# First edges of a sorted list found by matmul, a subtraction given to GpSimd, and one matmul stage put a round earlier

### What is the reference?

```python
h   = relu(layernorm(x))
agg = segment_sum(h[src], dst)                       # 256 wide
h1  = relu(agg @ W_rel + b_rel + h @ W_root)         # 512 wide
i, f, g, o = split(h1 @ W_ih.T + b_ih + b_hh, 4)
x   = x + (sigmoid(o) * tanh(sigmoid(i) * tanh(g))) @ W_fc + b_fc
h   = relu(layernorm(x))
s, m, mean = segment sum, maximum and mean of edge_attr (96 wide) by dst
z   = relu(concat([h, s, m, mean, u0]) @ W1 + b1)    # 1024 wide
out = x + h + z @ W2 + b2
```

### What was edited?

The 400-edge blocks, their gathers and the counting on ScalarE go. The last edge of each 128-edge chunk is read by a DMA of single elements (`prev`, `ends`); for each of 13 blocks of 128 chunks VectorE makes a 0/1 table that says which node first falls in which chunk, TensorE multiplies it by the destinations of the chunks (`rawD`, with the chunk's number as a 129th column), and VectorE counts in the 128 destinations that were found. The low halves of `h` are made on GpSimd, with four buffers `hs` in place of two, and the norms are made after groups 2, 4, 6 and 7 in place of 4 and 7. The edges are found after the last norms. The first gather of edge attributes also waits for a memset of its buffer. In a round, the product with W2 (`stage_E`) stands at the end of the round that makes z, not at the place after the first W_ih products of the next. A slow path for other inputs (`redo`) is changed too and is left out here.

```diff
 # SP, ahead of the loads of x
-            sp.dma_start(erow_i, dst[0:E].rearrange("(b s) -> s b", s=SB)[SB - 1:SB, :],
+            ends = dst.rearrange("(k p) -> k p", p=P)[:, P - 1:P]
+            by_chunk = ends[0:(NCB - 1) * P, :].rearrange("(b c) o -> c (b o)", c=P)
+            sp.dma_start(prev[1:P, 0:NCB - 1].bitcast(i32), by_chunk[0:P - 1, :],
+                         allow_slow_non_contiguous=True).then_inc(l_e, 16)
...
 # POOL
-            for t in range(NT):
-                pool.wait_ge(coarse_ready, t + 1)
-                if t >= SLOTS:
-                    pool.wait_ge(fine_used, t - SLOTS + 1)
-                pool.indirect_dma_start(fine[t % SLOTS], None, drows,
...
+            for g in range(NG):
+                pool.wait_ge(ln_h, g + 1)
+                nc.gpsimd.tensor_tensor(hs[g % len(hs)][:, :, D:2 * D], hg[g % 3], hs[g % len(hs)][:, :, 0:D],
+                                        ALU.subtract).then_inc(ln_split, 1)
+
+            h_written(pool)
             pool.wait_ge(sidx_ready, 1)
...
                 if first(f):
                     pool.wait_ge(bidx, 2)
+                    pool.wait_ge(zeroed, 2)
...
 # ACT
-            for t in range(NT):
-                if t >= 3:
-                    act.wait_ge(coarse_done, t - 2)
-                last = nc.scalar.activation(cjunk[t % 3], ends, ACT.Sign, bias=nodeh[:, t:t + 1], scale=-1.0,
-                                            accum_out=blk[:, t:t + 1])
...
 # PE, prologue
+            pe.wait_ge(sidx_ready, 1)
+            for b in range(NCB):
+                pe.wait_ge(uniq_ready, b + 1)
+                rows_b = P if b < NCB - 1 else TAIL
+                for t in tiles_of(b):
+                    if b == blocks_of(t)[0] and t % 3 == 0 and t // 3 >= FB:
+                        pe.wait_ge(found_used, t // 3 - FB + 1)
+                    at = (t - 4 * b + 1) * P
+                    last = mm(found[t // 3 % FB][t % 3], uniq[b % 2][0:rows_b, at:at + P], rawD[0:rows_b, b, :],
+                              t % 3 == 0 and b == blocks_of(t)[0], last_of(t) and b == blocks_of(t)[-1])
+                last.then_inc(uniq_used, 1)
 # PE, a round
                 if B:
                     stage_B(i - 2, (0, 1))
-                if E_:
-                    stage_E(i - 3)
                 piece_of(0)
...
                 piece_of(3)
+                if B:
+                    stage_E(i - 2)
 # DVE, prologue
+            def chunk_of(b):
+                n = P if b < NCB - 1 else TAIL
+                if b >= 2:
+                    dve.wait_ge(uniq_used, b - 1)
+                u = uniq[b % 2][0:n, :]
+                pro(ts(u, colB[0:n, :], prev[0:n, b:b + 1], None, ALU.is_gt))
+                stt(u, colB[0:n, :], endr[0:n, b:b + 1], u, ALU.is_le, ALU.mult).then_inc(uniq_ready, 1)
+
+            def place(q):
+                n = min(3, NT - 3 * q)
+                dve.wait_ge(uniq_used, blocks_of(3 * q + n - 1)[-1] + 1)
+                for t in range(3 * q, 3 * q + n):
...
+                    ts(junk[t % len(junk)], found[q % FB][t % 3][:, 0:P], node[:, t:t + 1], 0.0, ALU.is_lt, ALU.add,
+                       accum_out=start[:, t:t + 1]).then_inc(below_done, 1)
+                dve.wait_ge(below_done, 3 * q + n)
+                for t in range(3 * q, 3 * q + n):
+                    last = stt(start[:, t:t + 1], found[q % FB][t % 3][:, P:P + 1], float(P), start[:, t:t + 1],
+                               ALU.mult, ALU.add)
+                last.then_inc(found_used, 1)
...
             for g in range(NG):
                 stats(g)
-                coarse_out(g)
                 if g == 1:
+                    norms(0, 2)
                     raw_tables()
-                if g == HALF - 1:
-                    norms(0, HALF)
-                if g >= 2:
-                    place(g - 2)
                 if g == 3:
+                    norms(2, 4)
                     tables()
-                if g >= NG - 2:
-                    low_half(g - (NG - 2))
...
+                if g == 5:
+                    norms(4, 6)
+            norms(6, 7)
+            edges_of_blocks()
+            placed = 0
+            for b in range(NCB):
+                chunk_of(b)
+                while 3 * placed + 2 <= 4 * b - 6:
+                    place(placed)
+                    placed += 1
+            while 3 * placed < NT:
+                place(placed)
+                placed += 1
+            dve.wait_ge(found_used, placed)
+            dve.wait_ge(h_out[3], 16 * len(range(3, NG, len(hs))))
+            nc.vector.memset(x0f, 0.0).then_inc(zeroed, 1)
```

More of the change, by code:

```diff
@@ L43 @@
 NR = 2
-SB = 400
-NB = E // SB
+BT = 6
+REP = 2048
 LNG = 7
@@ L51 @@
 FAR = 10000000.0
-assert NU == 4 * NT and NT % LNG == 0 and E % SB == 0 and RC % GR == 0
+assert NU == 4 * NT and NT % LNG == 0 and EPAD % REP == 0 and RC % GR == 0
 def build(nc, x, src, dst, edge, wrel, brel, wroot, wih, bih, bhh, wfc, bfc, u0, w1, b1, w2, b2, out):
@@ L96, in build @@
         sidxT = sb("sidxT", [P, NCH], u32)
+        prev = sb("prev", [P, 13], f32)
+        endr = sb("endr", [P, 13], f32)
+        bbase = sb("bbase", [P, 13], f32)
         start = sb("start", [P, NT + 1], f32)
@@ L153, in build @@
         hg = [group(wihf, q * GX, f32) for q in range(3)]
+        x0f = xblk[0][:, :, :].rearrange("p k f -> p (k f)")
         hs = [group(W1h[:, :, :].rearrange("p k m -> p (k m)"), 0, f16),
-              group(W2[:, :, :].rearrange("p k m -> p (k m)"), 0, f16)]
+              group(W2[:, :, :].rearrange("p k m -> p (k m)"), 0, f16),
+              group(W1e[:, :, :].rearrange("p k m -> p (k m)"), 0, f16),
+              group(x0f, 0, f16)]
         rs_s, nm_s = rcnt, hasany
[L157 to L161, removed]
         NCB = -(-NCH // P)
@@ L166, in build @@
         xownf = xown[:, :, :].rearrange("p k f -> p (k f)")
-        raw = [w[:, 0:(NCB - 1) * P].rearrange("p (b c) -> p b c", c=P) for w in (x1f, xownf)]
-        raw_tail = [xownf[0:TAIL, 2000 + k * P:2000 + (k + 1) * P] for k in range(2)]
+        rawS = x1f[:, 0:(NCB - 1) * P].rearrange("p (b c) -> p b c", c=P)
+        rawS_tail = xownf[0:TAIL, 2000:2000 + P]
+        rawD = xownf[:, 0:NCB * (P + 1)].rearrange("p (b c) -> p b c", c=P + 1)
+        raw = [rawS, rawD[:, 0:NCB - 1, 0:P]]
+        raw_tail = [rawS_tail, rawD[0:TAIL, NCB - 1, 0:P]]
         raw_t = [u32, i32]
-        mv_all = xownf[:, 1700:1700 + 2 * NT].rearrange("p (t s) -> p t s", s=2)
-        lna_all, lnb_all = xownf[:, 1800:1800 + NT], xownf[:, 1850:1850 + NT]
+        mv_all = xownf[:, 2200:2200 + 2 * NT].rearrange("p (t s) -> p t s", s=2)
+        lna_all, lnb_all = xownf[:, 2300:2300 + NT], xownf[:, 2350:2350 + NT]
         giof = gio[:, :, :, :].rearrange("p g m n -> p (g m n)")
         zTf = zT[:, :, :].rearrange("p m n -> p (m n)")
[L174 to L179, removed]
+        colB = x0f[:, 2048:2048 + BT * P]
+        uniq = [giof[:, q * BT * P:(q + 1) * BT * P] for q in range(2)]
+        junk = [zTf[:, q * P:(q + 1) * P] for q in range(8)]
         xnegT = xneg[:, :, :].rearrange("p k f -> p (k f)").rearrange("p (f k) -> p f k", k=K)
@@ L183, in build @@
         shA, shB = xneg_row[:, 1024:1024 + P], xneg_row[:, 1152:1152 + P]
-        ones1 = xneg_row[0:1, 1280:1280 + P]
-        fl = xneg_row[0:1, 1408:1414]
+        fl = xneg_row[0:1, 1408:1416]
         si = xneg_row[0:1, 1420:1420 + 64].bitcast(i32)
@@ L193, in build @@
         browf = xneg_row[:, 2720:2720 + NT]
+        prev_n = xneg_row[0:1, 2840:2853]
         rcnt_tmp = xneg_row[:, 2780:2780 + NT]
@@ L210, in build @@
         pdrel = pdrel_f.rearrange("p (k j) -> p k j", k=KP)
+        rpiece = rows[:, 0:8, :].rearrange("p j n -> p (j n)").bitcast(i32)
+        rjunk = rows[:, 8:16, :].rearrange("p j n -> p (j n)").bitcast(f32)
         pBf = [b[:, :, :].rearrange("p m n -> p (m n)") for b in pB]
+        found = [[b[:, q * (P + 1):(q + 1) * (P + 1)] for q in range(3)] for b in (acc[:, :], pE[:, :], pBf[0], pBf[1])]
+        FB = len(found)
         rawT = [[acc[:, :], pE[:, :], pBf[0]], [pBf[1], pF[:, :], pv[:, :]]]
@@ L219, in build @@
         pd = sem("pd")
-        erow_ready, ends_ready, nodeh_ready = sem("erow_ready"), sem("ends_ready"), sem("nodeh_ready")
-        coarse_done, coarse_ready = sem("coarse_done"), sem("coarse_ready")
+        uniq_ready, uniq_used, found_used = sem("uniq_ready"), sem("uniq_used"), sem("found_used")
+        below_done = sem("below_done")
         raw_ready, raw_T, sidx_ready = sem("raw_ready"), sem("raw_T"), sem("sidx_ready")
-        fine_in = [sem(f"fine_in{q}") for q in range(SLOTS)]
-        fine_used = sem("fine_used")
         start_ready, shifted, bias_mm = sem("start_ready"), sem("shifted"), sem("bias_mm")
         zeroed = sem("zeroed")
+        r_need, r_got, r_tab = sem("r_need"), sem("r_got"), sem("r_tab")
         mcnt_ready, mcnt_T = sem("mcnt_ready"), sem("mcnt_T")
```

(150 more changed lines are left out.)

13 lines of the change are left out of this document (removed).

### What does the profiler show before the change?

How to read it: one execution, slowest core, us unless ns; L and a number is a source line. 1 busy time by engine, 2 the same in 40 slices (tenths; PEclk the granted TensorE clock), 3 DMA queues, 4 the chain that set the end, 5 groups by cost and what they waited for, 6 DMA issues and landing times.

```text
span 2307.1 us, 45500 instructions
## 1 busy us (share of the span) xinstructions
PE 1950.1 (85%) x13622; PEld 1734.2 (75%) x13623; DVE 1680.1 (73%) x2576; ACT 1716.5 (74%) x6085; POOL 1649.2 (71%) x1729
## 2 busy tenths in 40 slices
PE   1025998998998998998998998998989989989987
PEld 1003888887887887887887888887888888878887
DVE  7627677778778777777777776777787787786773
ACT  7415786887877877877878868878878878778782
POOL 6477777777777777777777777777777777777720
PEclk7557899999999999999999999999999999999998
DMA  8574544554545545544554544555545545455420
GB/s 269 184 250 154 162 161 158 163 161 161 177 150 163 178 150 162 174 155 157 173 160 154 172 158 152 172 160 155 169 159 163 162 160 172 152 157 176 150 85 8
DMA packets 135259, 372.45 MB, mean 161 GB/s; under 512 B 33948, under 2 KB 70236, under 8 KB 125260
## 3 DMA queue, kind: packets, MB, share of 16 engines
q0 software_dynamic: 92272, 329.69, 44.6%
q1 hardware_dynamic: 35822, 35.57, 5.0%
q10 hardware_dynamic: 7120, 6.71, 1.0%
HBM read 388.83 MB, written 12.85 MB: 174 GB/s over the span
## 4 chain that ended last, share of the span: by engine, by line
POOL 51%; issue 21%; ACT 9%; PE 8%; DVE 6%; DMA 5%; DVEq 0%; POOLq 0%; ACTq 0%
POOL rows L437 48%; PE pB L696 5%; ACT xneg L543 4%; DMA xblk<-in_edge,bnow 3%; POOL xblk L426 3%; ACT xown L557 2%; PE pF L696 1%; DVE part L1110 1%; PE acc L696 1%; DVE hot L1087 1%; ACT Wih L521 1%; DMA hsplit<-W1h 1%; DVE xblk L1105 1%; ACT zT L620 0%; DVE part L1101 0%
## 5 line engine op out<-in xcount | busy, mean ns | idle before, releaser
L437 POOL DMA_INDIRECT rows<-hsplit,sidxT x1563 | 1486.9, 951 | 503.1 <-issue 460.9
L543 ACT ACTIVATE xneg<-xblk,neg 128x96 f32<-128x96 f32 x2940 | 840.8, 467 | 316.4 <-DMA xblk<-in_edge,bnow 294.2
L696 PEld LDWEIGHTS pB<-h1T,Wih 128*128 128x128 f32 x4704 | 592.8, 207 | 41.4 <-issue 30.4
L696 PE MATMUL pB<-h1T,Wih 128*128 128x128 f32 x4704 | 602.4, 291 | 17.4 <-issue 14.5
L696 PE MATMUL acc<-rows,hot 128*128 x1764 | 426.4, 388 | 71.4 <-DMA rows<-hsplit,sidxT 70.9
L557 ACT ACTIVATE xown<-xblk,mask 128x96 f32<-128x96 f32 x1470 | 409.1, 462 | 0.0
L696 PEld LDWEIGHTS acc<-rows,hot 128*128 128x128 f16 x1764 | 241.2, 138 | 198.0 <-issue 90.6
L1101 DVE TENSOR_REDUCE part<-xneg 128x96 f32<-128x2880 f32 x98 | 308.9, 3152 | 89.7 <-ACT xneg L543 78.9
L696 PE MATMUL pB<-featT,W1e 96*128 96x128 f32 x2352 | 281.4, 277 | 0.2 <-ACT featT L488 0.2
L696 PEld LDWEIGHTS pB<-featT,W1e 96*128 96x128 f32 x2352 | 276.6, 193 | 5.3 <-ACT featT L488 0.4
L589 ACT ACTIVATE gio<-pB,gb 128x128 f32<-128x128 f32 x588 | 171.1, 361 | 141.8 <-PE pB L696 141.4
(11 more groups left out here) (186 smaller groups left out, 1861.3 us busy)
## 6 DMA issues: line engine op xcount, KB each, us to landing
rows<-hsplit,sidxT POOLq DMA_INDIRECT x1563, 2.8
xa<-in_x SPq DMA_DIRECT2D x49, 128.0 KB, 2.7
xf<-in_x SPq DMA_DIRECT2D x49, 128.0 KB
out<-ob SPq DMA_DIRECT2D x49, 128.0 KB
rows<-in_x SPq DMA_DIRECT2D x6, 896.0 KB, 8.9
hsplit<-W1h ACTq DMA_DIRECT2D x4, 896.0 KB, 4.3
Wih<-in_wih SPq DMA_DIRECT2D x3, 1024.0 KB, 8.9
hsplit<-W ACTq DMA_DIRECT2D x3, 896.0 KB, 4.4
```

The source lines that it names most:

```text
L437: pool.indirect_dma_start(rows[:, (u * GR + j) % RC, :], None, hsplit, bass.IndirectOffsetOnAxis(ap=sidxT[:, u * GR + j:u * GR + j + 1], a ...
L543: last = nc.scalar.activation(xnegT[:, :, k], xblk[r][:, k, :], ACT.Identity, bias=neg[:, r, k:k + 1])
L696: return nc.tensor.matmul(o, l, r, start=a, stop=b)
```

### How long did it take before?

| | before |
|---|---|
| span of the profile, us | 2307.1 |
| busy: PE / PEld / DVE / ACT / POOL | 85% / 75% / 73% / 74% / 71% |
| chain that ended last, share by engine | POOL 51%, issue 21%, ACT 9%, PE 8%, DVE 6%, DMA 5% |
| POOL row gathers | 1563, mean 951 ns, idle before them 503.1 us, of it 460.9 "issue" |
| POOL edge gathers | 98, mean 1012 ns |
| last gather issued (chain) | at 2190 us of the span |
| prologue, statistics of one group on DVE | 2.38 and 0.58 us |
| prologue, norms of three groups on DVE | 74.68 to 78.23 us |
| prologue, one group's relu and high half on ACT | 3.56 and 1.34 to 1.71 us |
| prologue, low half of a group on DVE | 2.02 us |
| prologue, write of one group of h | 4.0 to 5.1 us |

### What did the forecast say?

The prediction took GpSimd's gather stream as the bound: the first edge gather moves from 156.11 to about 123 us, a gain of about 33 us less small stalls and the tail, giving 2279 us, between 2262 and 2297.

### What happened to the run time?

Change in run time: -1.0%.

The changed kernel takes 2284.62 us (median of 4 runs, 2283.44 to 2287.24) against 2307.14 us before (2304.27 to 2311.64, taken beside it): a ratio of 0.990, with a 95% interval of 0.988 to 0.992, or 22.5 us less.

The account below looks back on a forecast made before the run.

Parts of the forecast that it names:

- the moment at which the gathers get going: GpSimd's gather stream: its start mainly sets the time; 1661 gathers at 1.25 us each fill about 2076 us.
- the last gather at 2190 us: End of GpSimd's gather stream: the last gather comes at 2190 us, and some 117 us of tail follow.
- What frees the start: Prologue: the seven groups of h come sooner, so row gathers start near 75 us, 41 us sooner than before.
- the low halves off the way: Prologue: with these, the block gathers and ScalarE's counting out of the way, h is last written near 75 us.
- the last norms were put near 55 us: Prologue: estimated from 3 us of statistics a group, 3.5 us for norms and 5 us on ScalarE.
- What limits the gain: Edge finding after the norms: start ready near 112 us, bnow near 123, so the first edge gather waits until 123.
- 26 us for 13 blocks: Edge finding on VectorE: two 768-wide steps of about 2 us a block, scaled from a 400-wide count of 0.62 us.
- 27 us for 17 readings of three tiles: Edge finding: 17 readings of three tiles at about 1.6 us each.
- The moved product: W2 product in each round: about neutral; a zT wait of some 1.1 us is absorbed by 2.24 us for xa.
- less some for small stalls and the tail: Whole span: an unsized deduction from the gain of about 33 us at the first edge gather.
- The strongest way to a slower kernel: TensorE's rounds: an unabsorbed 1.1 us wait in each of 46 rounds costs 51 us, about 2330 us; slower 0.04.

### Why was the prediction right, and where its terms were off?

**The main cause.** The kernel got 22.5 us faster because GpSimd's first edge gather starts 27.7 us sooner, at 128.4 us of the span in place of 156.1, and from that gather on the stream of GpSimd's gathers runs without a gap at its old pace (951 ns a row gather before and after). With the edges held back by 24.6 us and nothing else touched, the kernel took 25.8 us more and the gain was gone; with the first edge gather brought forward by 8.3 us it took 7.4 us less. The prediction said that the time is the moment at which the gathers get going, and that was right. It gave 2279 us, the runs 2284.62. (It put the last gather at 2190 us, with 117 us of tail behind it. That is only where the chain leaves the gathers: in the kernel before the last two edge gathers start at 2205.57 and 2224.16 us. No term of the forecast rests on it.)

**What frees the start: right, too early, and one cause not named.** The prediction said that the row gathers wait for the seven groups of `h`, and that these come sooner with the block gathers, the counting on ScalarE and the low halves off the way. They did come sooner: the last norms ended at 67.6 us in place of 78.2, and from there to the first row gather it took 15.8 us in place of 37.9. Moving the low halves gave nothing: made on VectorE again, the row gathers started at 81.84 us, no later than the 83.43 of the changed kernel. What the prediction did not name is that the kernel before, with two buffers for the groups of `h`, held ScalarE 2.4 to 4.2 us before each of its last four groups until a write had landed, 12.9 us in all; with four buffers no group waits for a write. How much of the earlier start is owed to the buffers, how much to the finer steps of the norms and how much to the removed counting was not tried.

It was also too early: the last norms were put near 55 us and the first row gather near 75, and they came at 67.6 and 83.4. Two costs of the change were not counted. The single elements of `dst`, read ahead of `x` on the same queue, held the loads of `x` by 10.7 us; with them loaded behind `x` the first row gather came at 75.2 us and the first edge gather at 120.1, 8.3 us sooner. And the subtractions on GpSimd were taken to be off VectorE's way. They were not: six of the seven stopped a VectorE operation until they ended, 17.3 us in all, where the seven subtractions take VectorE itself 14 us (2.02 us each). With the low halves made on VectorE the first edge gather came at 125.25 us instead of 128.37.

The Trainium skill, in SBUF — State Buffer, section "Who interferes with whom", says that GpSimd shares a pair of ports with VectorE, that a VectorE instruction with two SBUF inputs contends with a GpSimd instruction that reads SBUF, and that so does a `tensor_scalar` in a two-port mode; the one that comes second waits for the whole of the other. The trace agrees: the operations that took 3.4 to 3.9 us in place of 0.17 to 0.62 are of these kinds and end with GpSimd's or 0.4 us behind it; in which mode a `tensor_scalar` ran it doesn't show. The statistics, with one SBUF input, kept their 2.38 us for seven beside it, which fits the section's sentence on such instructions.

**What limits the gain: right in kind, its largest term too big.** The prediction named the edge finding, behind the norms, as the bound, and estimated 55 us for it with the memset: 26 us for 13 blocks, by scaling a counting operation of 0.62 us on 400 columns to two 768-wide steps, and 27 us for 17 readings of three tiles. The two steps took 0.62 and 1.02 us, not 2 us together, and a reading 1.1 us (79.70 to 80.83), not 1.6. The edge finding took 49.7 us (67.63 to 117.33), and 6.6 us of that were two stops by GpSimd, which the estimate did not have. That the estimate was too large covered some of the late start, by luck: the edges were ready at 117.4 us, against 112 forecast, and the first edge gather came at 128.4, against 123. By then the 32 row gathers, through at 125.2, were nearly as late, so finding the edges sooner could have given only about 3 us more.

**The moved product: right in the rounds, wrong at the end.** The prediction took the product with W2, put a round earlier, as about neutral, since its wait for zT (the relu of z, from ScalarE) would be absorbed in a later wait for xa (the tile's own h, from ScalarE). In the rounds it was neutral, though only half by that wait: TensorE's idle time for zT rose from 1.2 to 42.5 us, that for xa fell from 139.8 to 124.0 and that ahead of the W_ih products from 17.4 to 0.0, and GpSimd kept its pace. With the product put back alone the three were 1.2, 140.3 and 18.6 us. But in the last rounds no gather stream hides TensorE's order, and there the product stands ahead of the W_ih products that the end depends on: from the 97th edge gather on the span went from 101.5 to 106.9 us. With the product put back alone this stretch was 102.0 us again. So the term "less some for small stalls and the tail", which took about 3 us off a gain of 33, should have carried 5 us for the tail alone.

**The sum.** By the spans: 27.7 us less up to the first edge gather, 2.7 less in the stream, 5.3 more at the end, together 25.1. The strongest way to a slower kernel, 51 us from a wait in each round that nothing absorbs, did not come: such a wait of about a microsecond is there, but TensorE waits nearly that much less elsewhere in the round.

**What stays open.** The stream from the first to the 97th edge gather took between 2046.8 and 2052.7 us over six kernels with the same gathers, mostly by single row gathers that last longer than 0.95 us. That is as large as a gain of 3 us in the prologue: with the low halves on VectorE the prologue was 3.1 us shorter and the time only 0.5 us lower. What makes these gathers longer was not tried.

### What carries over to other kernels?

Where one engine's stream of work fills the span, find the event that lets it start and the one that it next stops for; both must come sooner, and the later of the two sets the gain. Look also at how many buffers a loop of "compute, then write out" turns over: with two, the next group can wait for a write to land. Before work is handed to GpSimd, look at which VectorE operations run beside it: a stop shows as a long small operation and not as idle time. Put DMAs of many single elements behind the loads that the first stage needs, and check a change of order in the rounds once more for the last rounds, where the gather stream that hides it is gone.

### What had not been expected of the hardware

- A DMA of 12 elements took 10.69 us to issue on SyncE's queue behind one of 1524 single elements; with the loads of `x` moved ahead of them, VectorE's first statistics of `x` started 10.1 us sooner, and the 12 elements, now behind `x`, took 17.33 us to issue. The 500 single elements of the kernel before had landed by 4.8 us. The Trainium skill, in DMA: Bandwidth & Descriptors, section "Rules for kernel authors", says that a last dimension that isn't contiguous becomes one descriptor per element. The trace doesn't show the descriptors by themselves, but a DMA of 6 KB that holds its queue fits.
- A subtraction of 128 x 1792 took GpSimd 3.57 to 3.59 us (4.40 and 4.14 where it ran into VectorE's 768-wide steps) against 2.02 us on VectorE, and cost VectorE up to 3.4 us of waiting that the profile counts as busy.
